# Layer 1's features as two scaled float16 parts in place of three bfloat16 parts, in a two-layer graph attention kernel

## What was changed

The S features are multiplied by a scale per head, as the N features were, and then split as high = x / 2048 in float16 and low = x - 2048 * high in float16, for both pairs. VectorE does all of it; GpSimd's products and subtractions and ScalarE's rounding of the low part are gone. Both kinds of matmul have 130 columns. The eight blocks of sums of a head lie three to a PSUM bank and leave in two evacuations. GpSimd combines high and low of all eight blocks with two operations and no longer multiplies by a scaled copy of the rows R. The waits follow.

```diff
-    NS, NN = 3 * CF, 2 * CF
+    NP = 2 * CF
+    BLOCKS = 2 * CH
+    PER_BANK = 512 // NP
...
-        Sw = sb("Sw", [P, NJ, H, 3, CF], bf16)
+        Sw = sb("Sw", [P, NJ, H, 2, CF], fp16)
         Sv = sb("Sv", [P, NJ, H, 2, CF], fp16)
...
-        S_AT = ((0, 0), (0, NS), (1, 0), (2, 0))
-        N_AT = ((1, NS), (1, NS + NN), (2, NS), (2, NS + NN))
+        S_AT, N_AT = [[(b // PER_BANK, b % PER_BANK * NP) for b in range(first, first + CH)] for first in (0, CH)]
...
-                wait_alone(pool, S["exp_ready"], 4 * ph)
-                pool.tensor_tensor(v[1][:, :, :], v[1][:, :, :],
-                                   scale[:, :].unsqueeze(1).to_broadcast([P, NJ, H]), ALU.mult)
-                pool.tensor_tensor(Rs[:, :, :], R[:, 0:H, :].rearrange("p u j -> p j u"),
-                                   scale_inv[:, :].unsqueeze(1).to_broadcast([P, NJ, H]), ALU.mult)\
-                    .then_inc(S["scaled"], 1)
-                wait_alone(pool, S["scaled"], ph)
-
...
-                def rest(t):
-                    high = Sv[:, CH * t:CH * t + CH, :, 0, :].rearrange("p j h e -> p (j h) e")
-                    wait_alone(pool, S["n_high"], NC * (ph - 1) + (t + 1))
-                    pool.tensor_tensor(raw_of(t), raw_of(t), high, ALU.subtract).then_inc(S["n_rest"], 1)
-
-                for t in range(NC):
-                    wait_alone(pool, S["s_made"], NC * (ph - 1) + (t + 1))
-                    vs = v[1][:, CH * t:CH * t + CH, :].rearrange("p j h -> p (j h)").unsqueeze(2)
-                    pool.tensor_tensor(raw_of(t), raw_of(t), vs.to_broadcast([P, CH * H, CF]), ALU.mult)\
-                        .then_inc(S["n_made"], 1)
-                    if t:
-                        rest(t - 1)
-                rest(NC - 1)
...
-                        ns, nn = numS[:, :, 0:CF], numN[:, :, 0:CF]
+                        ns, nn = num[:, 0:CH, 0:CF], num[:, CH:BLOCKS, 0:CF]
...
-                        low = numN[:, :, CF:2 * CF]
-                        pool.tensor_scalar(low, low, 1 / LOW, None, ALU.mult)
-                        pool.tensor_tensor(ns, ns, numS[:, :, CF:2 * CF], ALU.add).then_inc(S["b_sum"], 1)
+                        high, low = num[:, :, 0:CF], num[:, :, CF:NP]
+                        pool.tensor_scalar(low, low, 1 / LOW, None, ALU.mult).then_inc(S["b_sum"], 1)
                         done(0)
-                        pool.tensor_tensor(nn, nn, low, ALU.add)
-                        pool.tensor_tensor(ns, ns, numS[:, :, 2 * CF:3 * CF], ALU.add).then_inc(S["b_sum"], 1)
+                        pool.tensor_tensor(high, high, low, ALU.add).then_inc(S["b_sum"], 1)
                         done(1)
-                        r_rows = Rs[:, :, :].rearrange("p (c k) h -> p c k h", k=CH)[:, c, :, h:h + 1]
+                        r_rows = R[:, h, CH * c:CH * c + CH].unsqueeze(2)
                         pool.tensor_tensor(nn, nn, r_rows.to_broadcast([P, CH, CF]), ALU.mult)\
                             .then_inc(S["b_sum"], 1)
...
-                    nc.scalar.activation(v[L][:, :, :], dd[L][:, :, :], ACT.Exp, scale=LEAKY)\
-                        .then_inc(S["exp_ready"], 1)
-                    if L == 1:
-                        nc.scalar.activation(wv[:, :, :], dd[1][:, :, :], ACT.Exp)
+                    if L == 0:
+                        nc.scalar.activation(v[0][:, :, :], dd[0][:, :, :], ACT.Exp, scale=LEAKY)\
+                            .then_inc(S["exp_ready"], 1)
+                    else:
+                        nc.scalar.activation(v[1][:, :, :], dd[1][:, :, :], ACT.Exp, scale=LEAKY)
+                        nc.scalar.activation(wv[:, :, :], dd[1][:, :, :], ACT.Exp).then_inc(S["exp_ready"], 1)
+                        act.wait_ge(S["x2_ready"], H * NC * (ph - 1) + 1)
                     nc.scalar.activation(w[L][:, :, :], dd[L][:, :, :], ACT.Exp, scale=1 - LEAKY)
...
-                def low(t):
-
-                    act.wait_ge(S["n_rest"], NC * (ph - 1) + (t + 1))
-                    nc.scalar.activation(Sv[:, CH * t:CH * t + CH, :, 1, :].rearrange("p j h e -> p (j h) e"),
-                                         S1[:, CH * t:CH * t + CH, :]
-                                         .rearrange("p j (h e) -> p (j h) e", h=H)[:, :, 0:CF],
-                                         ACT.Copy, scale=LOW).then_inc(S["sv_ready"], 1)
...
-                        nc.scalar.activation(numS[:, 0:2, :].rearrange("p k e -> p (k e)"), acc[:, 0, 0:2 * NS],
-                                             ACT.Copy)
-                        nc.scalar.activation(numS[:, 2:4, :], acc[:, 1:3, 0:NS], ACT.Copy)
-                        nc.scalar.activation(numN.rearrange("p (b k) e -> p b (k e)", b=2),
-                                             acc[:, 1:3, NS:NS + 2 * NN], ACT.Copy).then_inc(S["b_moved"], 1)
+                        full = PER_BANK * (BLOCKS // PER_BANK)
+                        nc.scalar.activation(num[:, 0:full, :].rearrange("p (b k) e -> p b (k e)", k=PER_BANK),
+                                             acc[:, 0:BLOCKS // PER_BANK, 0:PER_BANK * NP], ACT.Copy)
+                        nc.scalar.activation(num[:, full:BLOCKS, :].rearrange("p k e -> p (k e)"),
+                                             acc[:, BLOCKS // PER_BANK, 0:(BLOCKS - full) * NP], ACT.Copy)\
+                            .then_inc(S["b_moved"], 1)
...
                             for k in range(CH):
                                 bank, col = S_AT[k]
 
-                                nc.tensor.matmul(acc[:, bank, col:col + NS],
+                                nc.tensor.matmul(acc[:, bank, col:col + NP],
                                                  bits[:, g % BRING, 1, jj // 2, of_pair(jj % 2, k * P, P)],
                                                  Sw[:, j, h, :, :].rearrange("p a e -> p (a e)"),
                                                  start=j == 0 and col == 0, stop=j == NJ - 1, skip_group_check=True)
                             for k in range(CH):
                                 bank, col = N_AT[k]
-                                last = nc.tensor.matmul(acc[:, bank, col:col + NN],
+                                last = nc.tensor.matmul(acc[:, bank, col:col + NP],
                                                         bits[:, g % BRING, 0, jj // 2, of_pair(jj % 2, k * P, P)],
                                                         Sv[:, j, h, :, :].rearrange("p a e -> p (a e)"),
-                                                        start=False, stop=j == NJ - 1, skip_group_check=True)
+                                                               start=j == 0 and col == 0, stop=j == NJ - 1,
+                                                        skip_group_check=True)
...
-            nc.vector.tensor_scalar(scale_inv[:, :], scale_inv[:, :], 1.0, 2.0 ** -14, ALU.max, ALU.mult)\
+            nc.vector.tensor_scalar(scale_inv[:, :], scale_inv[:, :], 1.0, 2.0 ** -14 / LOW, ALU.max, ALU.mult)\
...
-                def split_features(t, halves=(0, 1)):
+                def enlarge():
+
+                    dve.wait_ge(S["exp_ready"], 4 * ph - 1)
+                    scale_b = scale[:, :].unsqueeze(1).to_broadcast([P, NJ, H])
+                    nc.vector.tensor_tensor(wv_big[:, :, :], wv[:, :, :], scale_b, ALU.mult)
+                    nc.vector.tensor_tensor(v_big[:, :, :], v[1][:, :, :], scale_b, ALU.mult)\
+                        .then_inc(S["scaled"], 1)
+                    dve.wait_ge(S["ones_ready"], ph)
+                    dve.wait_ge(S["scaled"], ph)
+                    dve.wait_ge(S["x2_ready"], H * NC * (ph - 1) + 1)
+
+                def multiply(t):
+
+                    js = slice(CH * t, CH * t + CH)
+                    raw = S1[:, js, :].rearrange("p j (h e) -> p (j h) e", h=H)[:, :, 0:CF]
+                    if t:
+                        dve.wait_ge(S["parts_ready"], NC * (ph - 1) + t)
+                    by_wv, by_v = [of[:, js, :].rearrange("p j h -> p (j h)").unsqueeze(2)
+                                   .to_broadcast([P, CH * H, CF]) for of in (wv_big, v_big)]
+                    nc.vector.tensor_tensor(split, raw, by_wv, ALU.mult).then_inc(S["part_made"], 1)
+                    nc.vector.tensor_tensor(raw, raw, by_v, ALU.mult).then_inc(S["part_made"], 1)
+
+                def halve(t):
 
                     js = slice(CH * t, CH * t + CH)
                     i = NC * (ph - 1) + t
...
-                    parts = Sw[:, js, :, :, :].rearrange("p j h a e -> p (j h) a e")
-                    if 0 in halves:
-                        if t == 0:
-                            dve.wait_ge(S["ones_ready"], ph)
-                            dve.wait_ge(S["exp_ready"], 4 * ph)
-                            dve.wait_ge(S["x2_ready"], H * NC * (ph - 1) + 1)
-                        else:
-                            dve.wait_ge(S["sw_ready"], i)
-                        ws = wv[:, js, :].rearrange("p j h -> p (j h)").unsqueeze(2)
```

(116 more changed lines are left out.)

## The program it belongs to

```python
def _L1_gnn_ref(node_feats, adj_matrix, W, b, a):
    ...
    f = (jnp.einsum('bni,oi->bno', node_feats, W) + b).reshape(B, N, H, c)
    ...
    logits = jax.nn.leaky_relu(s_src[:, :, None, :] + s_dst[:, None, :, :], ALPHA)
    logits = jnp.where(adj_matrix[..., None] == 1, logits, NEG_INF)
    probs = jax.nn.softmax(logits, axis=2)
    out = jnp.einsum('bijh,bjhc->bihc', probs, f)

# --- layer 0 (one head, slope 0.2) ---
h = jnp.maximum(_layernorm(x, axis=-1), 0.0)
x = x + _L0_gnn_ref(h, adj, L0_gnn_W, L0_gnn_a_src, L0_gnn_a_dst)
# --- layer 1 (four heads) ---
h = jnp.maximum(_layernorm(x, axis=-1), 0.0)
x = x + _L1_gnn_ref(h, adj, L1_gnn_W, L1_gnn_b, L1_gnn_a)
```

## Where the time went without the edit

| what | value |
|---|---|
| time, median of 3 runs | 2749.26 us (2748.63 to 2749.8) |
| span of the profiled execution | 2748.5 us |
| mean granted TensorE clock | 0.960 |
| TensorE matmuls (PE) busy | 2470.7 us, 90% |
| VectorE (DVE) busy | 2024.0 us, 74% |
| ScalarE (ACT) busy | 1629.2 us, 59% |
| GpSimd (POOL) busy | 1394.1 us, 51% |
| S matmuls, 195 columns, line L858 | 966.1 us busy, 248 ns each |
| N matmuls, 130 columns, line L864 | 755.6 us busy, 221 ns each |
| evacuations of a head (three), L695, L697, L698 | 0.50, 0.49 and 0.61 us in one head |
| cast of a quarter of the S features (1040 elements to bfloat16), L975 | 701 / 702 / 2561 ns (least, median, most) |
| subtraction, float32 result, L977 | 1244 / 2848 / 2851 ns |
| subtraction, bfloat16 result, L983 | 1241 / 1243 / 1244 ns |
| GpSimd's subtraction of the same size, L442 | 2714 ns each |

### One profiled run, no edit

How to read it: one execution, slowest core, us unless ns; L and a number is a source line. 1 busy time by engine, 2 the same in 40 slices (tenths; PEclk the granted TensorE clock), 3 DMA queues, 4 the chain that set the end, 5 groups by cost and what they waited for, 6 DMA issues and landing times. The chain is left out here.

```text
span 2748.5 us, 56773 instructions
## 1 busy us (share of the span) xinstructions
PE 2470.7 (90%) x22198; PEld 2235.5 (81%) x22198; DVE 2024.0 (74%) x3326; ACT 1629.2 (59%) x3066; POOL 1394.1 (51%) x1757
## 2 busy tenths in 40 slices
PE   5987999979998899979999799997999979994786
PEld 4775999869997799958998599986999769993786
DVE  1558777587767777787776877759777677777896
ACT  4026666566656666656666666657666566662664
POOL 2113555545554455554555445554555445554576
PEclk9998999989999899989999899998999989997899
DMA  6641344224433144322433224421344214201010
GB/s 126 80 61 24 56 71 69 43 36 66 66 55 55 24 70 70 47 51 32 70 66 55 47 40 79 73 47 28 67 69 58 51 25 63 51 13 24 26 38 16
DMA packets 196585, 145.16 MB, mean 53 GB/s; under 512 B 142944, under 2 KB 144096, under 8 KB 196320
## 3 DMA queue, kind: packets, MB, share of 16 engines
q1 hardware_dynamic: 177888, 107.98, 16.6%
q0 software_dynamic: 18432, 33.56, 14.9%
HBM read 191.50 MB, written 50.66 MB: 88 GB/s over the span
## 5 line engine op out<-in xcount | busy, mean ns | idle before, releaser
L656 ACT ACTIVATE shared<-Rb,w 128x512 int8<-128x512 f32 x1728 | 1078.3, 719 | 306.0 <-DVE shared L1122 305.9
L839 PE MATMUL accA<-S,shared 128*128 128x257 f32 x4096 | 970.6, 390 | 40.4 <-DVE shared L1050 36.7
L858 PE MATMUL accB<-Sw,shared 128*128 128x195 bf16 x7680 | 966.1, 248 | 14.3 <-DVE shared L1126 12.2
L839 PEld LDWEIGHTS accA<-S,shared 128*128 128x128 f32 x4096 | 769.3, 194 | 145.3 <-DVE shared L1050 45.0
L864 PE MATMUL accB<-Sv,shared 128*128 128x130 f16 x7680 | 755.6, 221 | 0.0
L1050 DVE SCALAR_TENSOR_TENSOR shared<-Rb,w,mask 128x512 f32<-128x512 f32 x512 | 435.2, 864 | 356.2 <-PE accA L839 342.2
L858 PEld LDWEIGHTS accB<-Sw,shared 128*128 128x128 fp8e4 x7680 | 635.6, 98 | 57.9 <-issue 17.4
L864 PEld LDWEIGHTS accB<-Sv,shared 128*128 128x128 fp8e4 x7680 | 570.4, 98 | 0.0
L473 POOL TENSOR_SCALAR shared<-shared 128x260 f32<-128x260 f32 x128 | 142.5, 1113 | 606.1 <-ACT shared L698 603.2
L1122 DVE TENSOR_TENSOR shared<-shared,mask 128x512 uint32<-128x512 uint32 x432 | 335.2, 776 | 130.0 <-ACT shared L656 87.3
L1126 DVE TENSOR_TENSOR shared<-shared,mask 128x512 uint32<-128x512 uint32 x512 | 394.1, 770 | 10.4
(11 more groups left out here) (106 smaller groups left out, 2394.3 us busy)
## 6 DMA issues: line engine op xcount, KB each, us to landing
Rb<-R_dram SPq DMA_DIRECT2D x152, 256.0 KB, 3.5
adj_bytes<-in_adj POOLq DMA_DIRECT2D x128, 256.0 KB, 5.2
xb<-in_x SPq DMA_DIRECT2D x32, 512.0 KB, 4.0
out<-xb SPq DMA_DIRECT2D x32, 512.0 KB, 2.8
mask<-adj_bytes SPq DMA_TRANSPOSE x128, 4.4
shared<-in_W SPq DMA_DIRECT2D x2, 256.0 KB, 2.9
R_dram<-R_rows SPq DMA_DIRECT2D x8, 32.0 KB, 1.8
a_cols<-in_a SPq DMA_DIRECT2D x8, 0.2 KB, 10.9
```

Of the source, the lines that this page charges most:

```text
L656: last = nc.scalar.activation(cmp[:, slot, jj // 2, of_pair(jj % 2, 0, CI)], Rb[:, h, :], ACT.Sign, bias=w[1][:, JG * g + jj, h:h + 1], sc ...
L839: last = nc.tensor.matmul(accA[:, k, 0:F + 1], tiles[:, j % RING, k * P:(k + 1) * P], S0[:, j, 0:F + 1], start=j == 0, stop=j == NJ - 1)
L858: nc.tensor.matmul(acc[:, bank, col:col + NS], bits[:, g % BRING, 1, jj // 2, of_pair(jj % 2, k * P, P)], Sw[:, j, h, :, :].rearrange("p a ...
```

## Measured

Change in run time: -8.5%.

| | before | after |
|---|---|---|
| time, median | 2748.95 us (2748.26 to 2749.8, 4 runs) | 2513.85 us (2512.46 to 2514.04, 4 runs) |
| span of the profiled execution | 2748.5 us | 2510.6 us |
| mean granted TensorE clock | 0.960 | 0.966 |
| S matmuls with sums in accB, 7680 of them | 966.1 us busy | 750.3 us busy |
| GpSimd busy | 1394.1 us | 1151.4 us |

The ratio is 0.9147 with a 95% interval of [0.9134, 0.916]. The forecast was 2530 us, in a range of 2490 to 2600.

The account below looks back on a forecast made before the run. TensorE was taken to bound the steps where both layers run. Gains of 167 us (columns beside layer 0), 8 us (last stage's chunks) and 45 us (feature stage) summed to 220 us, so 2530 us, range 2490 to 2600.

Parts of the forecast that it names:

- The step per set: Two-layer steps: eight attention matmuls, repeating every 0.57 us, should take 0.46 us with 130 columns in all, so 0.11 us goes.
- The fear that weight loads would hold it at 0.50 us: Attention matmuls: weight loads, not columns, might set the pace at 130 columns, cutting the 197 us gain to 125 before losses.
- The loss to VectorE: Chunks beside layer 0: 85% of 197 us counted, 167 us, because VectorE, near full in some stretches, sometimes becomes the limit.
- The gain of the feature stage: Stage making the parts: about 30 us instead of 36 without GpSimd and ScalarE beside VectorE; 45 us over all phases.
- the small chains: Feature stage: the work beside VectorE's six operations a quarter, taking the stage from 25.5 us to about 30 us.
- 5 us net: Feature stage: the gain counted on each of seven phases, with 10 us in the last, 45 us in all.
- on the same data: Old feature stage: VectorE's multiply takes 1.40 and subtraction 2.85 us, against 1.24 at fastest, while GpSimd works on the same data.
- The last phase and the evacuations: Four chunks of the last stage, TensorE already partly idle and VectorE nearly full: 8 us gain, partly from the shorter evacuation.
- The way to a slower kernel: VectorE, alone with both pairs, delays every phase by 5 us more and starves TensorE: 2790 us; chance of slower 0.02.

## Afterwards

### Why the prediction was right

The change made the kernel 235 us faster (2748.95 to 2513.85 us), where 220 us (2530 us) were forecast. Two causes make it up. The larger one is that the matmuls of the selected edges' features stream 130 columns instead of 195: with that alone cut in the old kernel, but for the first node tile of each head, it took 2631.03 us, 116 us less; cut in a kernel that had the rest of the new arithmetic, the columns took it from 2658.81 to 2514.58 us, 144 us. The other is that the stage that makes the parts no longer has GpSimd working beside VectorE: with the 195 columns put back into the changed kernel it took 2658.81 us, 88 us less than before.

**The step per set was right.** The forecast took a set of eight matmuls from 0.57 to 0.46 us, in proportion to the columns. Measured is 0.453 us in the stretch read and 0.454 over the run. The fear that weight loads would hold it at 0.50 us did not come true.

**The loss to VectorE was foreseen, but counted too small.** Beside layer 0 there are 28 chunks, each with 64 sets (four heads of 16 node tiles). The forecast let 85% of their gain through, because VectorE would now and then be the limit, 167 us. With the measured step the full gain is 64 x 28 x 0.115 = 206 us. The trace gives 4.7 us in each of 21 chunks, and 7.0 us in each of the seven first chunks of a phase and what stands around them, once the stage's own 9.5 us are taken off: together 99 + 49 = 148 us, or 72%. That is close to the 144 us that the columns measured alone on the new stage. The rest, 2.7 us in three chunks of four, is mostly (2.1 us: 0.32 + 1.82) TensorE waiting for VectorE. At the head of these chunks VectorE has two groups of comparisons and the update of x, both longer than elsewhere while GpSimd works. The timelines of VectorE and then of GpSimd in the kernel after:

```profile
889.86 3.50 DVE L1061 TENSOR_SCALAR c<-Rb,w 128x512 uint8<-128x512 f32 x4
...
894.73 2.62 DVE L1061 TENSOR_SCALAR c<-Rb,w 128x512 uint8<-128x512 f32 x4
...
899.64 3.52 DVE L1036 SCALAR_TENSOR_TENSOR xb<-mean_h,alone_now,xb 128x256 f32<-128x256 f32 x4
```

```profile
899.65 1.11 POOL L448 TENSOR_TENSOR shared<-shared 128x520 f32<-128x520 f32 x1 [0.18 <-POOL shared L446]
900.94 0.62 POOL L451 TENSOR_TENSOR shared<-shared,R 128x260 f32<-128x260 f32 x1 [0.18 <-POOL shared L448]
901.74 0.74 POOL L454 TENSOR_TENSOR shared<-shared 128x260 f32<-128x260 f32 x1 [0.18 <-POOL shared L451]
```

And what TensorE waited for there:

```profile
903.88 2.00 PE L799 MATMUL accA<-S,shared 128*128 128x257 f32 x8 [0.32 <-DVE shared L1009]
907.70 0.39 PE L817 MATMUL accB<-Sw,shared 128*128 128x130 f16 x4 [1.82 <-DVE shared L1085]
```

The same four comparisons take 1.67 us right behind the feature stage (at 836.66 us), where GpSimd does nothing, and the same four operations of the update (the third row above) took 1.65 us in one chunk of a kernel in which they came a head later. With the update moved one head later the kernel took 2487.73 us, 26 us less, at the same work: for that part it was the pile of work in one head, and not VectorE's total. TensorE's wait for the bit masks fell from 59.4 to 21.2 us with it. Whether the two groups of comparisons themselves hold TensorE there stays open: a kernel that gave one of them to ScalarE took 2537.44 us, but in it VectorE waited 5.21 us for ScalarE, which stood behind an evacuation.

**The gain of the feature stage was under-sized.** The reason given was right: without GpSimd, VectorE's operations fall back to 1.24 and 0.70 us. Six of them were counted as 6.4 us a quarter. A quarter took 5.95 us (814.49 to 820.44 us), so four of them 23.8 us where 25.5 were counted. The step that was off is the size of what is left: the small chains took 3.2 us and were counted as 4.5, so that the stage was forecast at about 30 us and took 27.0, and the 6 us of difference were then cut once more to "5 us net", with 10 us in the last phase, 45 us in all. Measured were 9.5 us in a two-layer phase and 13.7 us in the last, 80 us in all. When GpSimd ran eight multiplications a phase on a tile of its own beside the new stage, the kernel took 2602.48 us, 89 us more than without: so GpSimd's work beside VectorE can cost that much by itself, and the forecast's remark that it works "on the same data" is not needed. In the kernel before, VectorE's subtraction and two casts (32 of each) took 164 us in all, 80 us more than at their shortest durations, which is about what the stages lost. The order of the operations and the waits for GpSimd's results are not needed to explain it.

**The last phase and the evacuations.** For the four chunks of the last phase 8 us were forecast from the columns and the shorter evacuation, and 6.4 us came (199.4 to 193.1 us), but from neither. With the 195 columns and three evacuations put back these chunks took 193.1 us too. With three evacuations in place of two the changed kernel took 2514.58 us against 2513.85. What is left is the new arithmetic outside the columns, GpSimd's shorter combining among it; no run isolates which part. That the number came near was luck.

**The sum came out well because two errors offset each other.** The columns gave less than was counted in the chunks beside layer 0 (148 for 167) and the stage more (80 for 45, as 7 x 9.5 + 13.7). The columns were 19 us too high, the stage 35 us too low, and the total only 15 us off. That is luck in part: the mechanisms were right, but two of the sizes were not. The way to a slower kernel had no part: VectorE, alone with both pairs, was feared to delay every phase by 5 us and was faster by 9.5.

**What stays open.** Taken in turn, the parts add up: 88 us for everything but the columns and the third evacuation (2747.03 to 2658.81 us), 144 us for the columns (to 2514.58), 1 us or nothing for the evacuation (to 2513.85). But the columns were worth only 116 us when cut in the old kernel, or about 131 by an estimate that adds the tile left at 195. So they gain 13 us more once the rest is changed. In the old kernel with the columns cut, TensorE waited 22 us for evacuations, and the one that was read had itself waited for GpSimd's combining; in the changed kernels, with two evacuations or three, it did not. The change also makes that combining shorter (10.2 us in one head there, 8.2 us in one here). That this is where the 13 us come from fits the numbers, but no run isolated it.

### What to carry to other kernels

Sharing an elementwise stage out to GpSimd can be worth less than nothing: count what it does to VectorE's operations beside it, which took 2.85 us for 1.24 in the kernel before and 2.42 us for 0.70 beside idle multiplications, before counting what it takes off. When the bounding engine gets faster, the average slack of the engine that feeds it (VectorE, busy for 78% of the span) says little; look for the one stretch where its work piles up, and move work in time before moving it to another engine, whose queue may stand behind something else. Distances between a mark that comes once a chunk divide such a gain more surely than busy times do: the S matmuls' busy time fell by 216 us, and the path gained about 148 from them.

### What was not expected of the hardware

With GpSimd multiplying a tile of its own, the two engines took turns and did not share in proportion: VectorE's operation took the rest of GpSimd's time and then nearly its own. This held for VectorE's float32 multiply (1.23 to 2.95 us), its scaling to float16 (0.70 to 2.42 us) and its fused subtraction (1.23 to 2.95 us). GpSimd paid as well: all 64 of its multiplications ended 1.77 to 1.78 us after the VectorE operation they had begun beside, so they took 2.16 us beside a scaling and mostly 2.70 beside an operation with two inputs. The Trainium skill, "SBUF — State Buffer", section "SBUF: two separate sides", calls the port pair of the two engines "an exclusive lock, not a bandwidth split", taken by VectorE's operations in a two-port mode, or with two inputs in SBUF against a GpSimd operation that reads SBUF; the durations here agree with that on both engines. Whether the one-input scaling, which was stretched too, ran in such a mode no row shows.

At the head of the last phase TensorE had been idle for 20 us, and its first sets ran at the lower of its two clocks, 1.2 GHz: four matmuls every 0.43 us instead of 0.23. The granted clock was 0.50 in the window from 2300 to 2320 us.

```profile
2317.53 0.59 PE L817 MATMUL accA<-Sw,shared 128*128 128x130 f16 x4 [20.28 <-DVE shared L1085]
2317.91 0.64 PE L823 MATMUL accA<-Sv,shared 128*128 128x130 f16 x4
2318.35 0.64 PE L817 MATMUL accA<-Sw,shared 128*128 128x130 f16 x4
```
